# A graph layer on one core: the edge weights move from the messages into the scatter's one-hot rows

**Profiler page.** How to read it: one execution, slowest core, us unless ns; L and a number is a source line. 1 busy time by engine, 2 the same in 40 slices (tenths; PEclk the granted TensorE clock), 3 DMA queues, 4 the chain that set the end, 5 groups by cost and what they waited for, 6 DMA issues and landing times.

```text
span 6706.2 us, 217175 instructions
## 1 busy us (share of the span) xinstructions
PE 5889.8 (88%) x67802; PEld 5625.9 (84%) x67802; DVE 6002.2 (90%) x7731; ACT 4047.3 (60%) x12090; POOL 5029.8 (75%) x6869
## 2 busy tenths in 40 slices
PE   0799999999999999999999999999999999999994
PEld 0788888888888888888888888888888888888883
DVE  3899999999999999999999999999999999999994
ACT  1566666666666666666666666666666666666661
POOL 1777777777777777777777777777777777777771
PEclk9999999999999999999999999999999999999996
DMA  4444444444444444444444443434444443434440
GB/s 88 78 88 85 87 85 87 89 84 88 85 87 86 86 89 84 88 85 87 88 86 88 85 87 85 87 84 87 85 87 87 86 88 83 89 83 87 84 89 21
DMA packets 1625996, 566.60 MB, mean 84 GB/s; under 512 B 1490408, under 2 KB 1574344, under 8 KB 1625543
## 3 DMA queue, kind: packets, MB, share of 16 engines
q1 hardware_dynamic: 1522789, 513.10, 34.6%
q0 software_dynamic: 103168, 53.03, 5.8%
HBM read 300.54 MB, written 5.61 MB: 46 GB/s over the span
## 4 chain that ended last, share of the span: by engine, by line
PE 73%; issue 12%; DVE 4%; another core or an unknown queue 3%; ACT 3%; SPq 2%; DVEq 1%; ACTq 0%; DMA 0%; POOL 0%; POOLq 0%
PE p L913 41%; PE pw L908 18%; PE p L999 4%; PE ph L896 2%; PE ph L885 2%; PE p L992 1%; PE p L942 1%; PE p L994 1%; ACT hot_t L695 1%; PE p L960 1%; DVE prods L1223 1%; SPq L430 1%; PE p L943 1%; SPq L425 0%
## 5 line engine op out<-in xcount | busy, mean ns | idle before, releaser
L913 PE MATMUL p<-identity,prods 128*128 128x128 f32 x29016 | 3625.8, 278 | 0.8 <-ACT gates_t L763 0.7
L602 POOL DMA_INDIRECT nodes<-x_rows,idx x3224 | 3124.3, 969 | 569.2 <-issue 497.7
L913 PEld LDWEIGHTS p<-identity,prods 128*128 128x128 f32 x29016 | 3285.7, 145 | 24.1 <-issue 1.3
L908 PE MATMUL pw<-w_stack,hid_t 128*128 128x128 bf16 x22568 | 1696.9, 222 | 121.4 <-issue 77.2
L908 PEld LDWEIGHTS pw<-w_stack,hid_t 128*128 128x128 bf16 x22568 | 1426.1, 99 | 221.2 <-issue 127.1
L1223 DVE TENSOR_TENSOR prods<-pw,M 128x1024 f32<-128x1024 f32 x806 | 977.7, 1213 | 29.2 <-PE pw L908 19.8
L1181 DVE TENSOR_TENSOR prods<-pw,V 128x2048 f32<-128x2048 f32 x403 | 914.4, 2269 | 13.9 <-PE pw L908 13.9
L1200 DVE TENSOR_TENSOR prods<-pw,S 128x1024 f32<-128x1024 f32 x403 | 491.9, 1221 | 322.3 <-PE pw L908 182.5
L792 ACT ACTIVATE off_hot<-node_iota,off_base 128x42 f32<-128x42 f32 x3216 | 752.8, 317 | 13.0
L1233 DVE TENSOR_TENSOR prods<-pw,VT 128x1536 f32<-128x1536 f32 x403 | 705.8, 1751 | 17.5 <-PE pw L908 14.4
L751 ACT ACTIVATE st_t<-p 128x128 f32<-128x128 f32 x403 | 112.2, 278 | 961.0 <-PE p L913 807.1
(11 more groups left out here) (129 smaller groups left out, 8289.7 us busy)
## 6 DMA issues: line engine op xcount, KB each, us to landing
dstb<-in_dst SPq DMA_DIRECT2D x403, 504.0 KB
nodes<-x_rows,idx POOLq DMA_INDIRECT x3224
emb_stack<-emb_parts SPq DMA_DIRECT2D x2418, 20.0 KB
emb<-in_emb_t SPq DMA_DIRECT2D x403, 40.0 KB
hid_t<-hid_parts SPq DMA_TRANSPOSE x806
idx<-in_src SPq DMA_DIRECT2D x403, 4.0 KB
xw<-x SPq DMA_DIRECT2D x403, 7.9 KB
vecs<-in_vec SPq DMA_DIRECT2D x403, 12.0 KB
```

The source lines that it names most:

```text
L602: nc.gpsimd.indirect_dma_start(nodes[:, p, t, side, :], None, x_rows, bass.IndirectOffsetOnAxis(ap=idx[:, p, side, t:t + 1], axis=0)).then ...
L908: mm = nc.tensor.matmul(pw[:, slot, t, :], hid_t[:, layer, a.par, t, :], w2_stack[:, lo:lo + W], start=True, stop=True)
L913: return nc.tensor.matmul(out, column, identity[:, :], start=first, stop=last, is_transpose=True)
```

**Starting point.**

- median of three runs: 6702.91 us (6702.83 to 6708.04)
- profiled execution, its own time: 6708.04 us
- its span in the trace: 6706.2 us
- granted TensorE clock, mean: 0.97
- first and last start of gates_t (403 of them): 223.1 and 6599.2 us
- TensorE busy (matmuls): 5889.8 us, 88%
- VectorE busy: 6002.2 us, 90%
- ScalarE busy: 4047.3 us, 60%
- GpSimd busy: 5029.8 us, 75%

**Task.**

```python
scal = a2 * (jnp.einsum('eu,euw->ew', s_t, Ass) + jnp.einsum('eu,euw->ew', vdot2, Avv))
gates = a2 * (jnp.einsum('eu,euw->ew', s_t, Bss) + jnp.einsum('eu,euw->ew', vdot2, Bvv))
vecs = a2 * (jnp.einsum('eu,euw->ew', s_t, Csv)[:, :, None] * sh1[:, None, :] + jnp.einsum('euk,euw->ewk', v_t, Cvs))
edge_out = jnp.concatenate([jnp.tanh(scal), (vecs * jnp.tanh(gates)[:, :, None]).reshape(E, 24)], axis=1)
edge_out = edge_out * norm[:, None]
return jax.ops.segment_sum(edge_out, edge_dst, num_segments=num_nodes)
...
x = _layernorm(x + _L0_gnn_ref(...), axis=-1)
```

**Modification.** GpSimd's product of tanh and weight (messages_scalar) is gone, and with it the tile th; tanh writes straight into the message tile. The one-hot rows are made as before, now into a tile hot_one, and ScalarE multiplies each of the 8 blocks of 42 columns by the weight of its edge, into hot. The matmul of messages and one-hot rows then gives the weighted sums. Weights are loaded one round earlier. For the last group and in the second program VectorE makes the rows and multiplies them in one operation.

```diff
--- before.py
+++ after.py
@@ tiles
-        th = sb("th", [P, 2, G, C])
+        hot_one = sb("hot_one", [P, G, WINDOW])
+        ends = msg[:, :, :].rearrange("p t (a w) -> p a t w", w=C)[:, 0:F // C + 1:F // C, :, :]
@@ SyncE
-            def load_weights(a):
+            def load_weights(a, windows, more):
                 p, s, two, last = a.par, a.index(), a.before(2), a.is_last()
-                wait(sp, msg_done, two.n(2, 1))
+                wait(sp, hot_done, two.n(windows, more))
...
-                    if three is not None:
-                        load_weights(three)
+                    if two is not None:
+                        load_weights(two, NW if is_general else 1, NW if is_general else 1)
@@ GpSimd
-            def messages_scalar(a, windows, more):
-
-                p = a.par
-                pool.wait_ge(wgt_in[p], a.k(16))
-                pool.wait_ge(th_out, a.n(1, 1))
-                wait(pool, scat_mm, a.n(windows, more))
-                ends = msg[:, :, :].rearrange("p t (a w) -> p a t w", w=C)[:, 0:F // C + 1:F // C, :, :]
-                nc.gpsimd.tensor_tensor(ends, th[:, :, :, :], late[:, p, :].unsqueeze(1).unsqueeze(3).broadcast_to(
-                    [P, 2, G, C]), ALU.mult).then_inc(msg_done, 1)
@@ ScalarE
-            def four_sums_back(a):
+            def four_sums_back(a, windows, more):
                 act.wait_ge(four_back, a.n(1, 1))
-                wait(act, msg_done, a.n(2))
-                nc.scalar.activation(th[:, :, :, :].rearrange("p a t w -> p (a t w)"), th_ps, ACT.Tanh).then_inc(th_out, 1)
+                wait(act, scat_mm, a.n(windows, more))
+                nc.scalar.activation(ends, th_ps.rearrange("p (a t w) -> p a t w", a=2, t=G), ACT.Tanh).then_inc(th_out, 1)
...
                 act.wait_ge(off_hot_done, a.n(G, G))
+                nc.scalar.activation(hot_one[:, :, :], off_hot[:, :, :], ACT.Relu, bias=1.0, scale=-1.0
+                                     ).then_inc(hot_one_done, 1)
+                act.wait_ge(hot_one_done, a.n(1, 1))
+                act.wait_ge(wgt_in[p], a.k(16))
                 wait(act, scat_mm, a.before(2).n(1, 1))
-                nc.scalar.activation(hot[:, p, :, :], off_hot[:, :, :], ACT.Relu, bias=1.0, scale=-1.0).then_inc(hot_done, 1)
+                for t in range(G):
+                    ins = nc.scalar.activation(hot[:, p, t, :], hot_one[:, t, :], ACT.Copy, scale=late[:, p, t:t + 1])
+                ins.then_inc(hot_done, 1)
@@ TensorE
             def scatter(a, beside, is_general):
-                pe.wait_ge(msg_done, a.n(2, 2))
+                pe.wait_ge(msg_done, a.n(1, 1))
@@ VectorE
             def messages_vector(a):
                 dve.wait_ge(q_done, a.n(2, 2))
-                dve.wait_ge(msg_done, a.n(2, 1))
+                dve.wait_ge(th_out, a.n(1, 1))
```

More of the change, by code:

```diff
@@ L291, in build_gnn_layer @@
         off_hot_done = sem("off_hot_done")
+        hot_one_done = sem("hot_one_done")
         scat_mm = sem("scat_mm")
@@ L619, in body @@
                         emb_less_second(At(0, 0))
-                    three_on, zero, one, two, four = (stage(at, by, i) for by in (3, 2, 1, 0, -2))
-                    windows, more = (NW, 1) if is_general else (1, 0)
+                    three_on, zero, one, two = (stage(at, by, i) for by in (3, 2, 1, 0))
                     if zero is not None:
@@ L638, in body @@
                         gathers(zero, 0, (3,))
-                    if four is not None:
-                        messages_scalar(four, windows, more)
                     if zero is not None:
@@ L837, in body @@
                     if four is not None:
-                        four_sums_back(four)
+                        four_sums_back(four, NW if is_general else 1, 1 if is_general else 0)
                     if zero is not None:
@@ L1275, in q_first @@
                 dve.wait_ge(osum_out, a.n(1, 1))
-                wait(dve, msg_done, a.n(2))
+                wait(dve, msg_done, a.n())
                 nc.vector.tensor_tensor(q_near, osum[:, 3, :, :].unsqueeze(1).broadcast_to([P, 3, G, C]),
@@ L1296, in one_hot_of, with weighed @@
                 return nc.vector.tensor_tensor(
-                    hot[:, par, :, :], node_iota[:, :].unsqueeze(1).broadcast_to([P, G, WINDOW]),
+                    hot_one[:, :, :], node_iota[:, :].unsqueeze(1).broadcast_to([P, G, WINDOW]),
                     rel[:, par, :].unsqueeze(2).broadcast_to([P, G, WINDOW]), ALU.is_equal)
+            def weighed(par):
+                return nc.vector.tensor_tensor(
+                    hot[:, par, :, :], hot_one[:, :, :], late[:, par, :].unsqueeze(2).broadcast_to([P, G, WINDOW]), ALU.mult)
             def one_hot(a):
@@ L1303, in one_hot @@
                 dve.wait_ge(late_in[p], a.k(32))
+                dve.wait_ge(wgt_in[p], a.k(16))
                 dve.wait_ge(base_f_done, a.n(1, 1))
@@ L1310, in one_hot @@
                 dve.wait_ge(rel_done, 1)
-                one_hot_of(p).then_inc(hot_done, 1)
+                one_hot_of(p).then_inc(hot_one_done, 1)
+                dve.wait_ge(hot_one_done, a.n(1, 1))
+                weighed(p).then_inc(hot_done, 1)
             def only_fresh(a):
@@ L1338, in scatter_general @@
                 dve.wait_ge(rel_done, a.n(1, 1))
+                dve.wait_ge(wgt_in[a.par], a.k(16))
                 dve.sem_inc(windows_begun_dve, 1)
@@ L1342, in scatter_general @@
                     dve.wait_ge(rel_moved, a.n(NW, 1) + w)
-                    one_hot_of(a.par).then_inc(hot_done, 1)
-                    dve.wait_ge(hot_done, a.n(NW, 1) + w)
+                    one_hot_of(a.par).then_inc(hot_one_done, 1)
+                    dve.wait_ge(hot_one_done, a.n(NW, 1) + w)
+                    weighed(a.par).then_inc(hot_done, 1)
                     nc.vector.tensor_scalar(rel[:, a.par, :], rel[:, a.par, :], -float(WINDOW), None,
```

**Estimate beforehand.** The prediction took TensorE and VectorE as both nearly full, with ScalarE's gates_t as a link between them. It added 403 x 0.8 = 322 us for the delay and nothing for GpSimd's product, giving 7025 us, range 6850 to 7190.

**Effect.** The kernel now needs 8.7% more time.

The changed kernel takes 7282.89 us (median of 8 runs, 7272.44 to 7292.65) against 6702.87 us (median of 8) for the kernel before: ratio 1.0869, 95% interval 1.0855 to 1.0882, that is 580 us more. The profiled execution has a span of 7270.6 us, 564 us more than before.

The account below looks back on a forecast made before the run.

Parts of the forecast that it names:

- Nothing later waits for [GpSimd's product] ... so I count nothing for it.: On GpSimd: removing the product, 164.7 us in all, counted as no gain, since VectorE reads the messages long after.
- the way to 6680 us: Other side: idle time before osum_t hides the whole delay, gathers about 0.4 us earlier give back a little; faster: chance 0.06.
- Eight calls take 2.1 us and stand ahead of gates_t.: On ScalarE: eight weight products, 317 ns each, 1.87 us overlapped, 2.1 with a wait; 0.68 us idle leaves gates_t 1.4 later.
- TensorE's additions come 1.2 us late.: On TensorE, each round: additions need gates_t, which comes 1.4 us later; 0.2 us of slack leaves 1.2 us.
- 0.8 us of it stay, 322 us in all.: Per round, 0.8 of TensorE's 1.2 us delay reaches the total through the fill VectorE awaits: 403 x 0.8 = 322 us.
- ScalarE's unexplained idle time before osum_t takes up part of the delay.: On ScalarE before osum_t: 390.4 us of idle time was expected to absorb part of the 1.2 us delay.

**Why the prediction was wrong.**

The prediction was 7025 us (6850 to 7190), slower; measured were 7283 us. The side was right, the reason mostly wrong.

**The main cause of the loss is that GpSimd's product of tanh and weight had also been a brake, and the change took the brake away.** Waiting for tanh, it held GpSimd's fifth gather of each round back. Without it the fifth gather starts right behind the fourth, in a stretch in which TensorE's results reach the other engines late anyway. The fill for VectorE's third products comes later still, and VectorE, the busiest engine before (90%), waits 759.5 us for it instead of 322.3 us. Shown from both sides: the changed kernel with nothing but that wait put back, and no work behind it, has a ratio of 1.0083 to the kernel before instead of 1.0869; and the kernel before with its fifth gather issued ahead of the product, and nothing else touched, has 1.0537. VectorE's idle time before the third products parts the kernels the same way: 322 us before, 475 us with the wait put back, 593 us with the fifth gather first, 760 us in the changed kernel.

Step by step:

- *"Nothing later waits for [GpSimd's product] ... so I count nothing for it."* This step failed. The question asked was who waits for the product; what mattered is what stood behind the product in GpSimd's own order. The kernel before's row said it: 698.4 us of idle time before the product, 1.7 us a round, which would all become earlier gathers. The prediction even named the earlier gathers, but as a small gain (the way to 6680 us). It also took them to be 0.4 us earlier; the fifth came 2.4 us earlier in its round (6.39 instead of 8.77 us behind the first), since the wait went with the product. That one gather, moved alone, cost 5.4%.
- *Eight calls take 2.1 us and stand ahead of gates_t.* Right: 316 ns each, and 1.87 us for the eight from the first start to the last end. ScalarE's wait before gates_t went from 272.7 to 8.2 us.
- *TensorE's additions come 1.2 us late.* Too large: TensorE waited 296.9 us there, 0.74 us a round.
- *0.8 us of it stay, 322 us in all.* Mis-sized by far for the calls alone. Eight such calls added to the kernel before, in the same place, gave 1.0049, about 33 us. TensorE's idle time before its additions grew by 322 us there, but 205 us of it came out of its idle time elsewhere, and its own work took 102 us less, at a higher mean clock (188 us instead of 402 us of the span at the lower level). On top of the lost brake the products cost more: without them the changed kernel has 1.0672 and with them 1.0869, about 130 us. That was for their place and not for ScalarE's work: moved behind gates_t they left a ratio of 1.0641, and in ScalarE's idle time ahead of its copy st_t 1.067, as without any.
- *ScalarE's unexplained idle time before osum_t takes up part of the delay.* It didn't. With eight such calls added to the kernel before, and nothing else, it was 398.9 us instead of 390.4, and it was 583.7 us in the changed kernel. An idle time whose releaser isn't named needn't be slack. Nor does its sum measure the loss: with the wait for tanh put back it was 680.3 us, and the kernel lost 0.8%.
- *The clock* wasn't in the prediction. The mean granted clock fell from 0.970 to 0.951: 310 us more of the span at half speed, which would be about 155 us of TensorE's work if it were never idle then (an estimate); its busy time rose by 191 us. We read the lower clock as a follower of the longer waits, since both bare moves of the gather moved it too: 0.988 with the wait for tanh put back and 0.949 with the fifth gather ahead of the product, against 0.956 to 0.961 for the kernel before on that chip. No run held the clock and changed the rest, so how much of the loss goes through it isn't shown.

The range missed because it held the errors of one term only, the eight calls. That these were over-counted, 322 us for about 33 us alone, made up for a part of the brake, which wasn't counted at all: the number came nearer than the reasoning by luck.

What stays open is why a gather on GpSimd makes TensorE's results late. Two readings stand. In the first, the results come only when the row of gathers that GpSimd runs freely has ended: ScalarE's long waits before its copy osum_t ended 1.6 to 1.8 us after the start of its last gather, the fourth in the kernel before and the fifth in the changed one (no later gather could have started by then). With the product moved one gather earlier, so that only three run freely, VectorE's wait for its third products fell from 322.3 to 23.7 us, but the time only to a ratio of 0.9981, while ScalarE then waited 494.2 us for GpSimd's later work. In the second, the late stretch costs because it now meets the load of the destinations (504 KB): the long waits ended 0.2 us after that load was issued in the kernel before and 1.6 us after it in the changed one. No run parts the two, and the profile names no releaser for the wait. Open too are 1.3 points of the loss: the changed kernel without its products has 1.0672, the moved gather alone 1.0537.

**What to carry to other kernels.**

Before an operation is taken off an engine that isn't the bottleneck, read its idle time as well as its own: a wait in an in-order queue also sets when all that stands behind it starts. Where transfers stand behind it, put the bare wait back as the first experiment: it is one line, and here it took away nine tenths of the loss. A forecast shouldn't spend idle time that has no named releaser; here such time took up nothing.

**What the runs showed of the hardware.**

- A gather issued by GpSimd made results of TensorE late that don't read it (the late fill reads w_stack and hid_t): issuing one of eight gathers a round 2.4 us earlier (median distance from the round's first gather 6.41 instead of 8.77 us) cost 5.4%, and VectorE's idle time before the products of that fill grew from 322.3 to 593.4 us. In the changed kernel's round shown the two gathers start 1.27 us apart (3026.86 and 3028.13), and osum_t's wait is 3.25 us, 2.08 us in the round of the kernel before.
- A small delay of TensorE can cost much less than it lasts. With eight more calls on ScalarE, TensorE waited 298 us more for gates_t, and the mean granted clock was 0.986 instead of 0.970; the kernel lost 33 us.
- The same kernel took 6712.8 us on one chip and 6819.65 us on another, 1.6% more, which is three times what the eight calls cost.
